# Expert stage of a graph network block: head in groups of five tiles, mixer rows first, expert weights last, 16-bit slot one-hots

**Profiler page.** The page is one execution under the profiler, slowest core; times in us unless marked ns, Lnnn a source line. Parts: engine busy times, 40 slices in busy tenths (PEclk is TensorE's granted clock), DMA queues, the critical chain, the costliest instruction groups (busy, mean ns, idle before and its releaser), DMA issues. The chain is left out here.

```text
span 2250.9 us, 30173 instructions
## 1 busy us (share of the span) xinstructions
PE 1614.0 (72%) x8214; PEld 1061.9 (47%) x8214; DVE 1358.4 (60%) x3877; ACT 647.2 (29%) x2130; POOL 1023.4 (45%) x1023
## 2 busy tenths in 40 slices
PE   6568885057777777764427797898897871699996
PEld 6456652034444444433314465565564551665654
DVE  8797788267877777774236646556555566522322
ACT  2224420045664466442200111122111110123332
POOL 3001210677777777500177775566555100055553
PEclk9789996566787777775657788898788875589998
DMA  3111210444445444600355444444434209023332
GB/s 116 71 66 68 94 56 2 131 124 124 124 125 143 124 124 123 104 3 26 102 173 163 143 128 118 124 113 122 122 108 117 32 13 322 15 54 56 54 58 32
DMA packets 112086, 220.46 MB, mean 98 GB/s; under 512 B 30830, under 2 KB 73116, under 8 KB 108732
## 3 DMA queue, kind: packets, MB, share of 16 engines
q0 software_dynamic: 53952, 133.20, 24.5%
q1 hardware_dynamic: 38550, 63.88, 8.7%
q10 hardware_dynamic: 19430, 21.51, 2.9%
HBM read 190.98 MB, written 28.47 MB: 97 GB/s over the span
## 5 line engine op out<-in xcount | busy, mean ns | idle before, releaser
L937 POOL DMA_INDIRECT rows_h<-table,src_col x840 | 833.5, 992 | 613.0 <-POOLq L125 255.1
L1225 PE MATMUL ps_o<-rows_h,to_dst 128*128 128x260 f32 (+1 forms) x1680 | 617.9, 488 | 157.6 <-DVE acc L1081 89.3
L1081 DVE TENSOR_TENSOR acc<-acc,ps_o 128x260 f32 (+1 forms) x840 | 355.3, 423 | 267.8 <-PE ps_o L1225 217.9
L1225 PEld LDWEIGHTS ps_o<-rows_h,to_dst 128*128 128x128 f32 x1680 | 339.4, 231 | 330.7 <-issue 193.0
L1131 ACT ACTIVATE rows_h<-rows_h 128x64 f32<-128x64 f32 x1260 | 301.7, 332 | 0.0
L1063 DVE TENSOR_SCALAR to_dst<-iota_row,dst_col,weight 128x128 f32<-128x128 f32 x420 | 143.7, 355 | 21.6 <-issue 14.8
L1844 POOL DMA_INDIRECT out<-y_out,into_i x56 | 88.4, 1579 | 107.9 <-DVE y_out L1985 87.6
L1057 DVE TENSOR_SCALAR to_dst<-iota_row,dst_col 128x128 f32<-128x128 f32 x420 | 118.5, 292 | 17.6 <-issue 13.9
L1836 POOL DMA_INDIRECT by_run<-routed_rows,from_i x56 | 54.9, 981 | 139.7 <-DVEq L1967 123.0
L2089 PE MATMUL ps_xt<-ffn_w,xgT 128*128 x224 | 108.2, 606 | 0.7 <-ACT xgT L2017 0.7
L1484 ACT ACTIVATE mix_gT<-ps_up,mix_b_col 128x512 f32<-128x512 f32 (+1 forms) x56 | 36.0, 642 | 241.4 <-PE ps_up L1576 241.4
(11 more groups left out here) (495 smaller groups left out, 2590.4 us busy)
## 6 DMA issues: line engine op xcount, KB each, us to landing
dst_b<-dst_row SPq DMA_DIRECT2D x24, 1120.0 KB, 6.3
rows_h<-table,src_col POOLq DMA_INDIRECT x840, 2.8
lo_b<-lo_row SPq DMA_DIRECT2D x20, 640.0 KB, 3.9
ffn_w<-in_L_ffn_W ACTq DMA_DIRECT2D x2, 4096.0 KB, 30.3
mix_xg<-xn_rows ACTq DMA_DIRECT2D x12, 514.0 KB, 4.3
table<-tabrow POOLq DMA_DIRECT2D x25, 130.0 KB, 2.6
table<-tabrow SPq DMA_DIRECT2D x25, 129.0 KB, 2.3
xn_rows<-by_run POOLq DMA_DIRECT2D x5, 642.5 KB, 4.9
```

Of the source, the lines that this page charges most:

```text
L937: pool.indirect_dma_start(rows[:, t % ROWS, :], None, table, bass.IndirectOffsetOnAxis(k["src_col"][:, t:t + 1], 0)).then_inc(gathered[t / ...
L1081: dve.tensor_tensor(at, at, ps_o[t % OUTS][:, 0:W], ALU.add).then_inc(S["added"], 1)
L1225: pe.matmul(ps_o[t % OUTS][:, 0:W], to_dst[:, t % RING, :], rows[:, t % ROWS, :], start=True, stop=True).then_inc(S["summed"], 1)
```

**Old kernel.**

| | before |
|---|---|
| median of 3 runs | 2253.98 us (2253.43 to 2254.11) |
| the profiled execution | 2252.63 us, span 2250.9 us |
| busy share of the span | PE 72%, DVE 60%, POOL 45%, ACT 29% |
| mean granted clock of TensorE | 0.788 |
| expert stage: first instruction of its VectorE program | 1852.4 us |
| layer norm done and first transpose | 1903.5 us |
| first comparison of the slot phase | 1949.9 us |
| token list done, first gather | 1975.5 us |
| last weighted tile of the expert loop | 2237.5 us |

**Computes.**

```python
N, C = 3125, 256          # tokens, channels; E = 50000 edges
xn = _layernorm(x, axis=-1)
x = x + _L0_gnn_ref(xn, edge_index, ...) + _L0_mix_ref(xn[None], ...)[0]
x = x + _L0_ffn_ref(_layernorm(x, axis=-1)[None], ...)[0]

def _L0_gnn_ref(...):     # two graph attention layers; the second ends with
    out = out.mean(axis=1) + b          # b is L0_gnn_b2
def _L0_mix_ref(...):     # linear attention, then
    m = gelu(h2 @ W1 + b1) @ W2 + b2    # b2 is L0_mix_b2
    return m + fx
def _L0_ffn_ref(x, Wg, bg, bias, W1, b1, W2, b2):     # 8 experts, 256 -> 512 -> 256
    gate_logits = x_flat @ Wg + bg + bias
    topk_vals, topk_idx = jax.lax.top_k(gate_logits, 2)
    topk_w = jax.nn.softmax(topk_vals, axis=-1)
    combine = (one_hot(topk_idx, 8) * topk_w[..., None]).sum(axis=1)
    h = relu(einsum('td,edh->teh', x_flat, W1) + b1)
    y = einsum('teh,ehd->ted', h, W2) + b2
    return einsum('ted,te->td', y, combine)
```

**Modification.** The expert stage's head is reordered. The mixer's rows get a buffer for all 25 tiles and are loaded ahead of the small operands; the expert weights are loaded last, from SyncE's queue, behind the stores. For each group of five tiles VectorE divides, adds and takes the moments, and scales a group behind the next one's moments; ScalarE does the normalizing, interleaved with its copies of the transposed tiles, and the stores of the group follow. The second graph bias is added by the mixer, as a second row of its bias product. The lane and tile one-hots and the token numbers are 16-bit, and the token number is kept less half of the token count, so that it is exact in that type. Buffers of the expert loop lie in the mixer rows' buffer.

```diff
-        self.b2_row = sb("mix_b2_row", [1, C])
+        self.b2_row = sb("mix_b2_row", [2, C])
...
-        sp.dma_start(self.b2_row[:], a["L0_mix_b2"].rearrange("(o n) -> o n", o=1)).then_inc(S["w_in"], 16)
+        for j, name in enumerate(("L0_mix_b2", "L0_gnn_b2")):
+            sp.dma_start(self.b2_row[j:j + 1, :], a[name].rearrange("(o n) -> o n", o=1)).then_inc(S["w_in"], 16)
...
-                        pe.matmul(dn[i // 2][:, i % 2 * C:(i % 2 + 1) * C], k["ones"][0:1, :], self.b2_row[:], start=i % 2 == 0, stop=False,
+                        pe.matmul(dn[i // 2][:, i % 2 * C:(i % 2 + 1) * C], k["ones"][0:2, :], self.b2_row[:], start=i % 2 == 0, stop=False,
...
-        bias_b = sb("gnn_b2_b", [P, C])
         rden = sb("rden_r", [P, NT, 1])
         halves, gap, mv = sb("halves_r", [P, NT, 6]), sb("gap_r", [P, NT]), sb("mv_r", [P, NT, 2])
         std, rstd = sb("std_r", [P, NT]), sb("rstd_r", [P, NT])
-        add = sb("add", [P, 2, GROUP, C])
+        nbias, add = sb("nbias_r", [P, NT]), sb("add", [P, NT, C])
+        groups = [range(t, t + GROUP) for t in range(0, NT, GROUP)]
         w1, w2 = sb("ffn_w1", [P, EX * CC, ED]), sb("ffn_w2", [P, EX * FE, C])
         b1_col, b2_b = sb("ffn_b1_col", [P, EX * FE]), sb("ffn_b2_b", [P, EX, C])
         wg = sb("wg", [P, CC, EX])
@@ -1753,21 +1754,23 @@
         size_i, size, start = sb("size_i", [P, EX], I32), sb("size", [P, EX]), sb("start", [P, EX])
         picked = sb("picked", [P, NT, EX])
         spot, spot_i, part_i = sb("spot", [P, 2, NT]), sb("spot_i", [P, 2, NT], I32), sb("part_i", [P, 2, NT], I32)
-        lane, tile_n, token = sb("lane", [P, 2 * NT]), sb("tile_n", [P, 2 * NT]), sb("token", [P, 2 * NT])
+        lane16, tile_n, token = sb("lane16", [P, 2 * NT], F16), sb("tile_n", [P, 2 * NT]), sb("token", [P, 2 * NT])
+        token16, upper, number16 = sb("token16", [P, 2 * NT], F16), sb("upper", [P, 2 * NT]), sb("number16", [P, P, 10], F16)
         COLS = 10
         assert 2 * NT % COLS == 0
         room = k["by_run"]
-        n_lane, n_tile = 2 * COLS * P, 2 * COLS * RT
-        on_lane = room[:, 0:n_lane].rearrange("p (y e l) -> p y e l", y=2, l=P)
-        on_tile = room[:, n_lane:n_lane + n_tile].rearrange("p (y e l) -> p y e l", y=2, l=RT)
+        n_lane, n_tile = COLS * P, COLS * RT
+        on_lane = room[:, 0:n_lane].bitcast(F16).rearrange("p (y l e) -> p y l e", y=2, l=P)
+        on_tile = room[:, n_lane:n_lane + n_tile].bitcast(F16).rearrange("p (y e l) -> p y e l", y=2, l=RT)
         xg = room[:, n_lane + n_tile:n_lane + n_tile + AHEAD * (C + EX)].rearrange("p (y c) -> p y c", y=AHEAD)
         found, empty = sb("found", [P, RT]), sb("empty", [P, RT])
         from_i, into_i = sb("from_i", [P, RT], I32), sb("into_i", [P, RT], I32)
-        later, owner = sb("later", [1, RT, EX]), sb("owner", [1, RT])
+        later = add[0:1].rearrange("p t c -> p (t c)")[:, 4 * ED + 6 * C:4 * ED + 6 * C + RT * EX].rearrange("p (t e) -> p t e", e=EX)
+        owner = sb("owner", [1, RT])
         owner_i = sb("owner_i", [1, RT], I32)
-        xgT = sb("xgT", [P, 2, C])
-        h_sb, hT = sb("h_sb", [P, 2, ED]), sb("hT", [P, 2, FE, P])
-        y_sum, y_out = sb("y_sum", [P, 2, C]), sb("y_out", [P, 2, C])
+        spare = add[:].rearrange("p t c -> p (t c)")
+        h_sb, hT = spare[:, 0:2 * ED].rearrange("p (y n) -> p y n", y=2), spare[:, 2 * ED:4 * ED].rearrange("p (y f n) -> p y f n", y=2, f=FE)
+        xgT, y_sum, y_out = (spare[:, 4 * ED + x * 2 * C:4 * ED + (x + 1) * 2 * C].rearrange("p (y n) -> p y n", y=2) for x in range(3))
         xn = acc[:].rearrange("p t c -> p (t c)")[:, 0:NT * C].rearrange("p (t c) -> p t c", c=C)
 
         def pt(name):
@@ -1776,14 +1779,15 @@
         ps_lg, ps_cnt, ps_low, ps_idx = pt("ps_lg"), pt("ps_cnt"), pt("ps_low"), pt("ps_idx")
         ps_x, ps_u, ps_h = ps_turn[0], ps_turn[1], ps_turn[2]
         ps_y = (ps_turn[3], ps_lg)
-        names = ("small_in", "bias_in", "b1_in", "w_in", "own", "var", "std", "xn_set", "turned", "xT_set", "lg_done",
+        names = ("small_in", "wg_in", "b1_in", "w1_in", "w2_in", "nbias_set", "own", "var", "std", "xn_set", "turned", "xT_set", "lg_done",
                  "gap_set", "gap_exp", "mask_set", "ranked", "cols_set", "col_used", "index_set", "used",
                  "r_out", "x_out", "comb_set", "comb_out", "token_set",
                  "xg_turned", "xgT_set", "up_done", "h_set", "h_turned", "hT_set", "down_done", "y_summed", "y_set", "stored")
         S = {n: sem("ffn_" + n) for n in names}
-        add_in = [sem(f"ffn_add_in{y}") for y in range(2)]
+        add_in = [sem(f"ffn_add_in{g}") for g in range(len(groups))]
         gathered = [sem(f"ffn_gathered{y}") for y in range(AHEAD)]
         comb = lg2
+        R_OUT = len(groups) + 1
 
         def experts_of(engine, i, n):
 
@@ -1795,36 +1799,38 @@
         with nc.Block() as block:
             @block.sync
             def _(sp):
-                sp.dma_start(bias_b[:], a["L0_gnn_b2"].partition_broadcast(P)).then_inc(S["bias_in"], 16)
-                sp.dma_start(wg[:], a["L0_ffn_Wg"].rearrange("(c p) n -> p c n", p=P)).then_inc(S["small_in"], 16)
+                sp.dma_start(wg[:], a["L0_ffn_Wg"].rearrange("(c p) n -> p c n", p=P)).then_inc(S["wg_in"], 16)
+                for g, ts in enumerate(groups):
+                    sp.dma_start(add[:, ts[0]:ts[-1] + 1, :],
+                                 mixed[ts[0] * P:(ts[-1] + 1) * P, :].rearrange("(t p) c -> p t c", p=P)).then_inc(add_in[g], 16)
                 sp.dma_start(gate_b[:, 0, :], a["L0_ffn_bg"].partition_broadcast(P)).then_inc(S["small_in"], 16)
                 sp.dma_start(gate_b[:, 1, :], a["L0_ffn_bias"].partition_broadcast(P)).then_inc(S["small_in"], 16)
                 sp.dma_start(b2_b[:].rearrange("p e c -> p (e c)"),
                              a["L0_ffn_b2"].rearrange("e c -> (e c)").partition_broadcast(P)).then_inc(S["small_in"], 16)
-                for gr in range(NT // GROUP):
-                    if gr > 1:
-                        sp.wait_ge(S["used"], gr - 1)
-                    rows = mixed[gr * GROUP * P:(gr + 1) * GROUP * P, :]
-                    sp.dma_start(add[:, gr % 2], rows.rearrange("(t p) c -> p t c", p=P)).then_inc(add_in[gr % 2], 16)
                 with nc.allow_non_contiguous_dma(reason="biases, one a partition"):
                     for e in range(EX):
                         sp.dma_start(b1_col[:, e * FE:(e + 1) * FE], a["L0_ffn_b1"][e].rearrange("(f p) -> p f", p=P)).then_inc(S["b1_in"], 16)
-                sp.wait_ge(S["used"], NT // GROUP)
-                sp.dma_start(out[0:(NT - 1) * P, :].rearrange("(t p) c -> p t c", p=P), r[:, 0:NT - 1, :]).then_inc(S["r_out"], 16)
+                for g, ts in enumerate(groups):
+                    sp.wait_ge(S["used"], ts[-1] + 1)
+                    full = min(ts[-1] + 1, NT - 1)
+                    sp.dma_start(out[ts[0] * P:full * P, :].rearrange("(t p) c -> p t c", p=P), r[:, ts[0]:full, :]).then_inc(S["r_out"], 16)
+                    sp.wait_ge(S["xn_set"], ts[-1] + 1)
+                    sp.dma_start(table[ts[0] * P:(ts[-1] + 1) * P, 0:C].rearrange("(t p) c -> p t c", p=P),
+                                 xn[:, ts[0]:ts[-1] + 1, :]).then_inc(S["x_out"], 16)
                 sp.dma_start(out[(NT - 1) * P:N, :], r[0:LAST, NT - 1, :]).then_inc(S["r_out"], 16)
-                for gr in range(NT // GROUP):
-                    sp.wait_ge(S["xn_set"], (gr + 1) * GROUP)
-                    sp.dma_start(table[gr * GROUP * P:(gr + 1) * GROUP * P, 0:C].rearrange("(t p) c -> p t c", p=P),
-                                 xn[:, gr * GROUP:(gr + 1) * GROUP, :]).then_inc(S["x_out"], 16)
+                sp.dma_start(w1[:], a["L0_ffn_W1"].rearrange("e (c p) n -> p (e c) n", p=P)).then_inc(S["w1_in"], 16)
+                sp.dma_start(w2[:], a["L0_ffn_W2"].rearrange("e (f p) n -> p (e f) n", p=P)).then_inc(S["w2_in"], 16)
                 sp.wait_ge(S["comb_set"], 1)
                 sp.dma_start(table[:, C:C + EX].rearrange("(t p) e -> p t e", p=P), comb[:]).then_inc(S["comb_out"], 16)
                 sp.wait_ge(S["comb_out"], 16)
-                sp.wait_ge(S["r_out"], 32)
+                sp.wait_ge(S["r_out"], 16 * R_OUT)
                 sp.wait_ge(S["stored"], 16 * RT)
 
             @block.gpsimd
             def _(pool):
-                pool.iota(token[:], [[0, 2], [P, NT]], base=1, channel_multiplier=1,
+                pool.iota(number16[:], [[1, P], [0, COLS]], base=0, channel_multiplier=0,
+                          allow_small_or_imprecise_dtypes=True).then_inc(S["token_set"], 1)
+                pool.iota(token[:], [[0, 2], [P, NT]], base=0, channel_multiplier=1,
                           allow_small_or_imprecise_dtypes=True).then_inc(S["token_set"], 1)
                 bound = pool.to_reg(N - 1)
 
@@ -1849,7 +1855,7 @@
                 pool.wait_ge(S["comb_out"], 16)
                 for i in range(AHEAD):
                     gather(i)
```

(102 more changed lines are left out.)

**Outcome.** Change in run time: -2.2%.

The changed kernel takes 2203.55 us (median of 4, 2202.88 to 2205.46) against 2253.7 us (median of 4) for the kernel before: a ratio of 0.9783, 95% interval 0.9771 to 0.9795. That is 50 us less; 2210 was forecast, with a range of 2201 to 2223. The profiled execution took 2203.14 us, with a span of 2201.4 us.

A forecast was written before the change was run, and what follows sets the result against it. The prediction took a serial head before the first gather as the place to gain, paced by TensorE, then VectorE in the slots: 2254 - 33 - 12 = 2209, taken as 2210 us, 2201 to 2223 in 8 of 10 cases.

The forecast's parts named there:

- the rows would come in time: Loads at the expert stage's head: group 0 of mixer rows at 1858.5 us, other groups ahead of the engines using them.
- the first transpose would come near 1869, and the pace stay at 1.17 us a tile: TensorE in the expert stage's head: first turn near 1869 instead of 1903.5 us, pace still 1.17 us a tile.
- The last gate product: End of TensorE's gate work before the slot phase: near 1900 us, not 1933, a term of -33 us.
- The tail: Time after the 25 tiles up to the last gate product: called small, with no size of its own.
- the slot phase would fall from 24.5 to 12.5 us: Slot one-hots and products before the first gather: 16-bit operands, VectorE setting about 2 us a block, -12 us.
- the last block: End of the slot phase: a last block on TensorE, counted within some 12.5 us for the phase.
- its 0.75 us for the lane comparison: VectorE in the slot phase: a 16-bit comparison of 1280 elements takes about 0.75 us, from 1.49 for 2560.
- a group would take VectorE some 4.5 us: VectorE in the layer norm: group 0 takes some 4.5 us, group 1 the same before group 0 is scaled.
- the expert loop would stay as it was: Expert loop after the first gather: a chain of scatters that stays at 262 us.
- The strongest way to the other side: Weights and stores crowd the first expert tiles, half clock stretches the loop 18%: 47 us back, 2257 us; slower 0.03.
- the weights would land before the expert tiles start: Expert weight loads, begun near 1895 us, land before the expert tiles start, near 1930.
- The sum: Whole kernel: 2254 - 33 - 12 = 2209 us, taken as 2210.

**Why the prediction was right, and where its terms were off.**

The main cause is a shorter serial path in the head of the expert stage: from the stage's first load to the first gather it fell from 123.2 to 75.3 us, 47.9 of the 49.5 us by which the profiled span fell. No single part of the change carries most of it. Three further kernels and the two traces split it into four:

| part of the change | us | how it is known |
|---|---|---|
| order of the loads, with a buffer for all rows | 16.2 | done alone on the kernel before: 51.3 to 35.1 us up to the first transpose; the kernel 17 to 18 us faster |
| groups normalized while later groups' moments run | 14.3 | undone alone: 75.3 to 89.7 us up to the first gather; the kernel 14 us slower |
| 16-bit slots | 13.2 | undone alone: 12.4 back to 25.6 us in the slot phase; the kernel 13 us slower |
| the rest: fused arithmetic, bias moved, moments by group, normalizing on ScalarE | 4.2 | what is left of 47.9. The old kernel with the new order of loads needed 35.1 us up to the first transpose, the changed kernel without the overlap of groups 30.8; up to there they differ in this rest alone. No run splits it further |

The parts are steps from the old kernel to the new one: the order of loads, then the rest, then the overlap of groups, then the slots. Their sizes come from the stretches of one trace each; the times of the whole kernels agree with them within their 5 us.

The place of the weights alone is worth less in the changed kernel. With the weights issued first again, and the rows still ahead of the small operands and in a buffer of their own, 7.6 us came back up to the first transpose, and the kernel took 8 us more. VectorE was 7.2 us late with the first group, another 0.4 us with the second and never after, since later groups are hidden behind its 5.1 us a group. This undoes only a part of the order, so it is no second measure of the 16.2 us.

**That the rows would come in time: right.** The prediction put the first group at 1858.5 us; it landed at 1856.3, 4.43 us after its issue, and VectorE waited for no later group.

**That the first transpose would come near 1869, and the pace stay at 1.17 us a tile: right.** It came at 1867.3, because the rows landed 2.2 us sooner than estimated. VectorE took 5.1 us a group where 4.7 was counted, and ScalarE 0.76 us a tile where about 0.8 was; both stay below the 5.9 us that TensorE takes for five tiles at a granted clock of 0.50. The last gate product ended at 1897.7 us, not near 1900, so this term was -35.5 us by the clock of the span (0.8 of it an earlier start) and not -33. Of the 2.3 us by which 1900 was late, 1.7 lie in the start of the first transpose. The tail is the other 0.6: 29.3 us for 25 tiles and a start at 1867.3 leave 1.1 us for it, where 1869 and 1900 leave 1.7.

**That the slot phase would fall from 24.5 to 12.5 us, by VectorE's pace of 2 us a block: right in the mechanism, with the last block too dear.** The 24.5 us end where VectorE reads the product. By that measure the phase now takes 11.2 us (1914.35 to 1925.52), so the term is -13.3 and not -12; up to the first gather it went from 25.6 to 12.4. The five blocks on VectorE took 10.3 us, as predicted. The prediction left about 2.5 us for the last block on TensorE, and it took 0.80. In float32 a block of ten columns took 4.3 us, by TensorE; in 16 bits it takes 2.04 us, by VectorE:

```profile
1919.09 0.82 DVE L1977 TENSOR_TENSOR by_run<-number,lane 128x1280 f16<-128x1280 f16 x1
1919.82 0.74 DVE L1980 TENSOR_TENSOR by_run<-by_run,token 128x560 f16<-128x560 f16 x1
1920.48 0.74 DVE L1975 TENSOR_TENSOR by_run<-iota_row,tile_n 128x560 f16<-128x560 f32 x1
1921.13 0.82 DVE L1977 TENSOR_TENSOR by_run<-number,lane 128x1280 f16<-128x1280 f16 x1
```

1280 elements (the lane comparison, L1977) take hardly longer than 560 (the token product, L1980), though in both rows all operands are 16-bit. They differ in layout: the lane comparison has its columns innermost in both operands, while the token product repeats one token number along its innermost dimension. The same two operations before the change, and the row of the edge sort's comparison, 16-bit and with its columns innermost:

```profile
L1957 DVE TENSOR_TENSOR by_run<-iota_row,lane 128x1280 f32<-128x1280 f32 x5 | 7.4, 1485 | 0.0
...
L1960 DVE TENSOR_TENSOR by_run<-by_run,token 128x560 f32<-128x560 f32 x5 | 3.7, 735 | 0.0
...
L511 DVE TENSOR_TENSOR at_lane<-number,lo 128x2560 f16<-128x2560 f16 x20 | 29.8, 1490 | 0.6
```

The Trainium skill, VectorE: DVE Perf Modes, section "What auto-detection actually checks", says that the packed mode is taken when every tensor is 16-bit with a step of one either way. By that rule the lane comparison has it, and the token product and the float32 tile comparison have not. The trace agrees: 1485 ns became 821 for 1280 elements, and 735 stayed 738 for 560. No run changes the layout alone. The prediction took its 0.75 us for the lane comparison from half of a row of 1.49 us that is the edge sort's product and not its comparison; the two rows are alike (1492 and 1490 ns), so nothing hung on it.

**That a group would take VectorE some 4.5 us, with the arithmetic fused: nearly right, 4.85 us for the first, and the fusing is worth little.** Two passes of 6.83 us and five additions of 1.49 us became 25 operations with 10.3 us of busy time, so VectorE saves some 11 us of work. But the arithmetic of moments is now done five times for five tiles instead of once for 25, which costs about 4 us, and the first fused operation must wait for the first rows, where the first old pass needed only the bias. Together with the moved bias and the normalizing on ScalarE, 4.2 us reach the path.

**That the expert loop would stay as it was: right.** From the first gather to the end it is 274.6 us for 275.4. The strongest way to the other side that the prediction named, weights and stores crowding the loop and a clock held at half through it, did not happen: the clock was granted at 0.81 in the first 23 us and at 0.97 in the rest, as before. That the weights would land before the expert tiles start is right too: they landed at 1922.5 us at the latest, and the first tile began at 1929.7. But another transfer came closer than the prediction saw. The store of the routing weights is issued at 1906.5 us behind the expert weights on the same queue and lands 18.2 us later, 1924.7, where it took 3.8 us before; the first gather needs it and starts at 1926.8. The answer of the trace for the loads and stores of the expert stage:

```profile
ffn_w<-in_L_ffn_W SPq DMA_DIRECT2D x2, 4096.0 KB, 22.7
...
routed_rows<-lg SPq DMA_DIRECT2D x1, 100.0 KB, 18.2
```

About 2 us more off the slot phase would have met this wait; that is an estimate from 1926.8 - 1924.7.

**The sum.** 2210 us was 6.5 us too high. The stretch up to the last gate product came out 2.5 us shorter than predicted, the slot phase 1.3 and the loop 0.8; 1 us is the rounding of 2209 up to 2210, and the rest lies in the base (2254 for 2253.7) and between the medians (50.2 us apart) and the profiled spans (49.5).

**What to carry to other kernels.**

In a serial head look for what the pace setter waits for before its first tile: here TensorE's 29 us of work stayed as they were, but began 36 us sooner, through the order of loads, through working in groups, and through less work ahead of it. Removing a load ahead of what is needed is worth its whole wait only where nothing else hides it: in the old structure, where every wait for rows stood on the path, the new order of loads with its larger buffer was worth 16 us; in the new one, putting the weights back in front cost 8, nearly all of it in the first group. When the work of the engine that sets the pace falls to a fifth, as the slot products' did, the gain is the step down to the next engine's pace (4.3 to 2.04 us a block), and it pays to look there for operands whose layout keeps the slow mode.

**What the runs showed of the hardware that was not expected.**

Two queues in use at once shared the DMA engines nearer to packets than to bytes. With the weights first, ScalarE's queue moved 1485 packets of about 2 KB, 3.04 MB, and SyncE's 1202, of which 288 were under 512 B and the others about 1 KB, 0.94 MB, in 12.2 us: 45% of the packets and 24% of the bytes for SyncE, and the first group of rows took 11.6 us to land, for 4.4 with the weights last. The Trainium skill, DMA: Bandwidth & Descriptors, section "Queues, rings and completion order", says that an engine goes round the queues that have work one packet at a time. The measured counts of this one run fit that rule roughly; its packet is a group of descriptors, which the counts here do not show.

A VectorE operation on 25 elements a partition took 3.99 us beside an iota of 1280 elements on GpSimd. The timelines of DVE and of POOL after the change, and the same operation before it:

```profile
1851.57 0.23 DVE L1868 MEMSET resets<- 128x200 f32 x1 [1.24 <-PEq L125]
1851.72 3.99 DVE L1869 TENSOR_SCALAR rden_r<-acc 128x25 f32<-128x25 f32 x1
```

```profile
1851.48 4.19 POOL L1831 IOTA number<- 128x1280 f16 x1 [92.84 <-POOLq L125]
```

```profile
1852.51 0.12 DVE L1863 TENSOR_SCALAR rden_r<-acc 128x25 f32<-128x25 f32 x1
```

It ended with the iota (1855.71 and 1855.67). It took 3.99 us in each of the three kernels with this iota and 0.12 us in each of the three without it. The memset that ran beside the iota was not slowed (0.23 us, as before). The Trainium skill, SBUF — State Buffer, section "SBUF: two separate sides", says that GpSimd and VectorE's two-port operations take a shared pair of ports for a whole instruction and the other one waits. The trace fits it, but shows only the two ends together; that this operation was a two-port one is not shown by any run. The stall cost nothing here, because the first rows land at 1856.3: with float32 slots, and so without the iota, the first fused operation came 4.91 us after the first issue, for 4.97 with it.
